# Tiles 0 and 1 of the experts taken into the last slots of the graph stage of a fused graph and mixture-of-experts kernel

## The edit

Normalisation moves from slot 10 to 9 of each group, routing from 16 to 15 (its second half and the mask now share slot 16), places from 19 to 17, so that the schedule ends with slot 59. The features are stored in two parts, of which the first holds what group 0 reads. The early table is built in two parts, for tiles 0 to 11 when three groups are placed (FIRST = 12) and for tiles 12 to 19 when four are, each spread over three slots, and in `xg` rather than in the arena. Tiles 0 and 1 are loaded ahead of the last group's stores, turned, scaled and split between slots 50 and 58, and layer 1 of tile 0 stands in slot 57. The late table is built in the steps of tiles 7 and 10 instead of between tiles 0 and 2. `keep_warm` has other counts. Output buffers move to the place of the features.

```diff
-U_SLOT = 10
-ROUTE_SLOT = 16
-PLACE_SLOT = 19
+U_SLOT = 9
+ROUTE_SLOT = 15
+PLACE_SLOT = 17
...
+    FIRST_GROUPS = EARLY_GROUPS - 1
+    FIRST = (2 * FIRST_GROUPS * GROUP * P - E * (TILE - 1)) // TILE // 2 * 2
...
-            sp.dma_start(feat_dram.rearrange("r (h l) -> h r l", l=LO),
-                         fparts[:, :, :, :].rearrange("p q f l -> p (q f) l")).then_inc(S["feat_kept"], 16)
-            load_x(1)
+            first = GROUP * P // LO
+            sp.dma_start(kept[0:first], parts[0:first]).then_inc(S["feat_kept"], 16)
             sp.wait_ge(S["feat_kept"], 16)
             sp.wait_ge(S["bias_moved"], 48)
             load_features(0)
+            sp.dma_start(kept[first:HI], parts[first:HI]).then_inc(S["feat_kept"], 16)
+            load_x(1)
+            sp.wait_ge(S["feat_kept"], 32)
             load_features(1)
...
             for g in range(GROUPS):
+                if g == GROUPS - 1:
+                    sp.wait_ge(S["early_table"], 1)
+                    for early_g in range(FIRST_GROUPS):
+                        sp.wait_ge(sent[early_g], 32 * GROUP)
+                    load_slot(0, 0)
+                    load_slot(1, 1)
...
-            sp.wait_ge(S["early_table"], 1)
-            for g in range(EARLY_GROUPS):
-                sp.wait_ge(sent[g], 32 * GROUP)
-            load_slot(0, 0)
-            load_slot(1, 1)
...
             for slot in range(LAST_SLOT):
+                if slot == TILES + 1:
+                    act.wait_ge(S["early_table"], 1)
+                    act.wait_ge(S["w1_in"], 16 * E)
+                    for s in range(2):
+                        e = act.value_load(slot_ei[0:1, s:s + 1], min_val=0, max_val=E - 1)
+                        high_weights(s, s, e)
+                    affine(0, 0)
+                if slot == TILES + 6:
+                    affine(1, 1)
+                    tanh(0, 0)
+                    tanh(1, 1)
...
+            def table_experts(first, end):
...
+                then(dve.tensor_tensor(early_a[:, 0:n, :], slot_no[:, 0:n].unsqueeze(2).to_broadcast(size),
                                        cum[:, 1, 4:4 + E].unsqueeze(1).to_broadcast(size), ALU.is_ge))
...
-            ROUTING = ((ROUTE_SLOT, route_first), (ROUTE_SLOT + 1, route_second), (ROUTE_SLOT + 2, route_mask),
-                       (PLACE_SLOT, route_places))
...
-                    if g == GROUPS - 2 and slot == GROUP * g + PLACE_SLOT:
-                        table_counts(early_fill)
+                    if slot == GROUP * g + ROUTE_SLOT:
+                        route_first(g)
+                    if slot == GROUP * g + ROUTE_SLOT + 1:
+                        route_second(g)
+                        route_mask(g)
+                    if slot == LAST_SLOT and g == 0:
+                        split_h(0, 0, 0)
+                        split_h(0, 0, 1)
+                    if slot == GROUP * g + PLACE_SLOT:
+                        route_places(g)
+                for groups, first, end in ((FIRST_GROUPS, 0, FIRST), (EARLY_GROUPS, FIRST, EARLY)):
+                    at = GROUP * (groups - 1) + PLACE_SLOT + 1
+                    if slot == at:
+                        dve.wait_ge(S["dest_ready"], groups)
+                        table_counts()
                         table_sums()
-                        table_rows(0, EARLY)
+                    if slot == at + 1:
+                        table_experts(first, end)
+                    if slot == at + 2:
+                        table_rows(first, end)
...
+                if slot in (TILES + 2, TILES + 4):
...
+                    low_weights(s, s, e)
+                    leads(s, s, 16)
+                if slot == TILES + 3:
+                    split_x(0, 0)
+                if slot == TILES + 7:
+                    split_x(1, 1)
+                    softmax(0, 0, 0)
+                    softmax(1, 1, 1)
...
-            late_counts()
-            late_sums()
-            for q in (0, 1):
-                expert_step(q, q, 16 * ((q + 1) // 2 + 1), experts, 0)
-            late_rows()
             dve.wait_ge(S["b2_in"], 16)
-            dve.wait_ge(sent[4], 32 * GROUP)
-            for q in (2, 3):
+            for q in (1, 2, 3):
                 expert_step(q, q, 16 * ((q + 1) // 2 + 1), experts, 0)
...
+                    expert_step(s, q, 64 * i + 32 + 16 * ((q + 1) // 2 + 1), experts, 4 * i + 2)
+                    if s == 7:
+                        late_counts()
+                        late_sums()
+                    if s == 10:
+                        late_rows()
...
-            keep_warm(150)
+            keep_warm(130)
...
                 if slot == TILES + 1:
                     pe.wait_ge(S["x1_ready"], TILES)
-                if slot > TILES:
-                    keep_warm(30 if slot == TILES + 1 else 10)
-                if slot == LAST_SLOT:
-                    keep_warm(50)
+                    turn_x(0, 0, 16)
+                    turn_x(1, 1, 16)
+                if TILES < slot < TILES + 8:
+                    keep_warm(20 if slot < TILES + 3 else 10)
+                if slot == TILES + 8:
+                    layer1(0, 0)
...
-            turn_x(0, 0, 16)
-            keep_warm(12)
-            turn_x(1, 1, 16)
-            keep_warm(60)
-            for q in range(4):
+            pe.wait_ge(S["logits_read"], GROUPS)
+            expert_step(1, 1, 32)
+            pe.wait_ge(S["dest_ready"], GROUPS)
+            for q in (2, 3):
```

More of the change, by code:

```diff
@@ L90, in gnn_ffn_kernel @@
     EARLY_GROUPS = GROUPS - 3
+    FIRST_GROUPS = EARLY_GROUPS - 1
+    FIRST = (2 * FIRST_GROUPS * GROUP * P - E * (TILE - 1)) // TILE // 2 * 2
     EARLY = (2 * EARLY_GROUPS * GROUP * P - E * (TILE - 1)) // TILE // 2 * 2
     assert SLOT_TILES - EARLY == 8 * SMALL + 4
-    assert SLOT_TILES % 8 == 0 and EARLY_GROUPS == RINGS - 1 and EARLY >= 4 + E
+    assert SLOT_TILES % 8 == 0 and EARLY_GROUPS == RINGS - 1 and EARLY >= 4 + E and 4 <= FIRST < EARLY
     with ExitStack() as ctx:
@@ L250, in gnn_ffn_kernel @@
         at_b2 = 2 * RW + 2 * KD * TILE
-        at_cmp = at_gt
+        at_cmp = at_feat + 8 * D
         assert at_b2 + E * D <= 4 * RW and RINGS == 5
-        at_y = at_b2 + E * D
-        assert at_y + 8 * D <= 5 * RW
+        at_y = at_feat
+        assert at_b2 >= 2 * RW + 2 * KD * TILE and at_b2 + E * D <= 4 * RW
         ybuf = view(at_y, 8 * D).rearrange("p (b h d) -> p b h d", b=4, h=2)
@@ L257, in gnn_ffn_kernel @@
         b2_bc = view(at_b2, E * D)
[L258 to L263, removed]
+        slot_f = view(at_cmp, SLOT_TILES)
+        same_e = view(at_cmp + SLOT_TILES, SLOT_TILES)
+        table = xg[:, :, :, :].rearrange("p b h r -> p (b h r)")
+        early_a = table[:, 0:EARLY * E].rearrange("p (s e) -> p s e", e=E)
+        early_b = table[:, EARLY * E:2 * EARLY * E].rearrange("p (s e) -> p s e", e=E)
+        early_f = table[:, 2 * EARLY * E:2 * EARLY * E + EARLY]
+        early_same = table[:, 2 * EARLY * E + EARLY:2 * EARLY * E + 2 * EARLY]
+        early_base = table[:, 2 * EARLY * E + 2 * EARLY:2 * EARLY * E + 2 * EARLY + E + 1]
+        at_late = at_cmp + 2 * SLOT_TILES
         LATE = SLOT_TILES - EARLY
@@ L399, in _ @@
                     load_x(RINGS)
[L402 to L407, removed]
             def load_slots(first, end):
@@ L414, in load_slots @@
                         load_slot(2 * i + b, b)
-            sp.wait_ge(S["early_table"], 1)
-            for g in range(EARLY_GROUPS):
-                sp.wait_ge(sent[g], 32 * GROUP)
-            load_slot(0, 0)
-            load_slot(1, 1)
-            sp.dma_start(b2_bc, b2.rearrange("e d -> (e d)").rearrange("(a n) -> a n", a=1).to_broadcast([P, E * D])).then_inc(S["b2_in"], 16)
+            for s in (2, 3):
+                sp.wait_ge(S["weight_ready"], s - 1)
+                sp.wait_ge(S["xt_ps"], s - 1)
+                load_slot(s, s % 2)
+                if s == 2:
+                    sp.wait_ge(sent[FIRST_GROUPS], 32 * GROUP)
+                    sp.dma_start(b2_bc, b2.rearrange("e d -> (e d)").rearrange("(a n) -> a n", a=1).to_broadcast([P, E * D])).then_inc(S["b2_in"], 16)
             sp.wait_ge(S["fill_ready"], 1)
             for e in range(E):
[L426 to L429, removed]
+                s = e + 2
+                if e >= 2:
+                    sp.wait_ge(S["weight_ready"], s - 1)
+                    sp.wait_ge(S["xt_ps"], s - 1)
+                    load_slot(s, s % 2)
                 row = sp.value_load(pad_at[0:1, e:e + 1], min_val=0, max_val=SPARE_AT - TILE)
@@ L434, in _ @@
             sp.wait_ge(S["late_table"], 1)
+            sp.wait_ge(sent[EARLY_GROUPS], 32 * GROUP)
             for g in range(GROUPS - 2, GROUPS):
@@ L613, in _, with affine, tanh, high_weights @@
             act.activation(fw[:, 6, :], fw[:, 9, :], ACT.Sqrt).then_inc(S["sqrt_out"], 1)
-            for slot in range(LAST_SLOT):
+            def affine(s, b, n=TILE):
+                act.wait_ge(S["xt_ps"], s + 1)
```

(166 more changed lines are left out.)

35 lines of the change are left out of this document (12 added, 23 removed).

## What the kernel has to compute

```python
deg = zeros(N).at[dst].add(1.0)              # 100000 edges, histogram
c = deg / (N - 1)
feats = concat([c*Wd+bd, (c*noise*0.1+c)*Wb+bb, 1/(c+1e-8)*Wc+bc, sqrt(c)*We+be], -1)
x = x + relu(feats @ W1 + b1) @ W2 + b2      # graph layer
xn = layernorm(layernorm(x)) * gamma + beta
logits = xn @ Wr + br
w, idx = softmax(top_k(logits, 2)), top_k_indices
for e in range(8):                           # experts, H = 512
    y += w_full[:, e] * (gelu(xn @ W1[e] + b1[e]) @ W2[e] + b2[e])
x = x + y
```

## Where the time went without the edit

| | |
|---|---|
| median of 3 runs | 574.06 us (572.42 to 578.04) |
| the profiled execution | 574.09 us, span in the profile 572.2 us |
| TensorE busy | 519.6 us, 91% of the span |
| VectorE busy | 465.8 us, 81% |
| ScalarE busy | 394.2 us, 69% |
| GpSimd busy | 321.7 us, 56% |
| chain that ended last | PE 60%, DVE 14%, POOL 10%, issue 7%, DMA 5% |

### One profiled run, no edit

The page is one execution under the profiler, slowest core; times in us unless marked ns, Lnnn a source line. Parts: engine busy times, 40 slices in busy tenths (PEclk is TensorE's granted clock), DMA queues, the critical chain, the costliest instruction groups (busy, mean ns, idle before and its releaser), DMA issues.

```text
span 572.2 us, 16082 instructions
## 1 busy us (share of the span) xinstructions
PE 519.6 (91%) x4773; PEld 491.2 (86%) x4774; DVE 465.8 (81%) x1207; ACT 394.2 (69%) x912; POOL 321.7 (56%) x305
## 2 busy tenths in 40 slices
PE   1679879999999886999999999999999999999991
PEld 1559876877778886999999999999999999999991
DVE  5999997677778779788888888788887887888870
ACT  3999602665566455587887887887887877877861
POOL 6001010037777774788888697545956644655675
PEclk9999879999999979799999999999999999999996
DMA  3930028259974472576665565534654553544544
GB/s 68 270 126 2 2 61 283 83 165 311 311 250 168 139 252 84 113 161 132 127 115 96 98 107 85 92 69 64 109 85 74 89 86 67 89 74 79 98 51 52
DMA packets 58190, 68.50 MB, mean 120 GB/s; under 512 B 12963, under 2 KB 44909, under 8 KB 58014
## 3 DMA queue, kind: packets, MB, share of 16 engines
q0 software_dynamic: 20736, 27.13, 27.6%
q1 hardware_dynamic: 37406, 40.78, 25.7%
HBM read 31.52 MB, written 36.34 MB: 119 GB/s over the span
## 4 chain that ended last, share of the span: by engine, by line
PE 60%; DVE 14%; POOL 10%; issue 7%; DMA 5%; ACT 1%; POOLq 1%; DVEq 0%; ACTq 0%; SPq 0%
POOL routed L526 9%; PE bank L1287 9%; PE bank L1288 9%; PE bank L1289 9%; PE bank L1306 7%; PE bank L1307 7%; PE bank L1305 7%; DVE arena L755 6%; PE bank L1274 4%; PE bank L1241 3%; PE bank L1207 2%; DMA out_dram<-arena,y_row 2%; DVE arena L759 2%; DMA xg<-routed 1%; DMA arena<-in_dst_dram 1%
## 5 line engine op out<-in xcount | busy, mean ns | idle before, releaser
L553 POOL DMA_INDIRECT out_dram<-arena,y_row x104 | 180.7, 1738 | 30.8 <-issue 28.1
L668 ACT ACTIVATE hbuf<-bank,b1cur 128x256 f32<-128x256 f32 (+1 forms) x224 | 97.8, 463 | 70.9 <-PE bank L1289 70.9
L526 POOL DMA_INDIRECT routed<-arena,dest x98 | 103.1, 1053 | 75.2 <-DVE dest L893 45.6
L1287 PE MATMUL bank<-xth,w1cur 128*128 128x256 f32 (+1 forms) x448 | 128.8, 288 | 9.1 <-DVE xtl L1044 9.1
L1289 PE MATMUL bank<-xth,w1cur 128*128 128x256 f32 (+1 forms) x448 | 127.7, 285 | 0.0
L1288 PE MATMUL bank<-xtl,w1cur 128*128 128x256 f32 (+1 forms) x448 | 127.6, 285 | 0.0
L1305 PE MATMUL bank<-w2h,hth 128*128 x432 | 126.1, 292 | 0.2 <-DVE htl L1055 0.2
L1306 PE MATMUL bank<-w2l,hth 128*128 x432 | 121.5, 281 | 0.0
L1307 PE MATMUL bank<-w2h,htl 128*128 x432 | 121.5, 281 | 0.0
L1287 PEld LDWEIGHTS bank<-xth,w1cur 128*128 128x128 f32 x448 | 86.7, 194 | 11.2 <-DVE xtl L1044 5.4
L1289 PEld LDWEIGHTS bank<-xth,w1cur 128*128 128x128 f32 x448 | 86.9, 194 | 0.0
(11 more groups left out here) (217 smaller groups left out, 922.6 us busy)
## 6 DMA issues: line engine op xcount, KB each, us to landing
xg<-routed SPq DMA_DIRECT2D x52, 259.0 KB
arena<-in_x_dram SPq DMA_DIRECT2D x6, 896.0 KB, 7.6
w2l<-in_L_ffn_W_dram SPq DMA_DIRECT2D x1, 4096.0 KB, 18.3
w1r<-in_L_ffn_W_dram SPq DMA_DIRECT2D x8, 512.0 KB, 5.7
out_dram<-arena SPq DMA_DIRECT2D x7, 512.0 KB, 5.4
routed<-pad_rows SPq DMA_DIRECT2D x9, 259.0 KB, 3.9
out_dram<-arena SPq DMA_DIRECT2D x6, 384.0 KB
out_dram<-arena,y_row POOLq DMA_INDIRECT x108
```

The lines of the kernel that those rows point to most:

```text
L526: pool.indirect_dma_start(out=routed[:, :], out_offset=bass.IndirectOffsetOnAxis(dest[0:rows, g % RINGS, k, j:j + 1], 0), in_=ring[g % RIN ...
L553: pool.indirect_dma_start(out=out[:, :], out_offset=bass.IndirectOffsetOnAxis(y_row[:, row, h:h + 1], 0), in_=ybuf[:, q, h, :], in_offset= ...
L668: act.activation(hbuf[:, b, m, 0:n], bank[2 + 2 * b + m // 2][:, (m % 2) * TILE:(m % 2) * TILE + n], ACT.Gelu, bias=b1cur[:, b, m:m + 1]). ...
L1287: pe.matmul(o, w1cur[:, b, 0, cols], xth[:, b, k, 0:n], start=(k == 0), stop=False)
```

## Timing with the edit

The edit cost 3.4% of the run time.

The changed kernel took 594.73 us, median of four runs (591.14 to 596.09), against 573.65 us before: a ratio of 1.0343 with a 95% interval of 1.0269 to 1.0418, so it is slower by 21.1 us. The profiled execution has a span of 591.5 us against 572.2 before.

The account below looks back on a forecast made before the run. The expert stage was taken as bound by TensorE, 98 to 100% busy, so an earlier tile 4 brings the end forward as much. Tile 4 some 17 us earlier, less 5 for the late table, about 12: 562 us, range 554 to 570.

Parts of the forecast that it names:

- The graph start, 1.4 us sooner: Before the graph stage: taking 20 of 150 filler products out moves the graph start forward by 1.4 us.
- Scattering starts near 117, and rows are there before the graph ends: Graph stage: places two slots of 1.8 us earlier; tiles 0 and 1 need 42 scatters, not 56, rows there near 170.
- The graph stage pays 3 us for the tables: VectorE in the graph stage: two tables of some 5 us among tiles with about 12 us of slack cost 3 us.
- The tables among the graph tiles: Graph stage: the two early tables built on VectorE between graph tiles, put at a cost of 3 us.
- Tile 4 comes some 17 us sooner, with the last graph tile near 182: Passage into the expert stage: graph ends near 182, first expert product near 194; tile 4 some 17 us earlier before late-table loss.
- The late table gives back 5 us: Expert stage: the late table, moved to tiles 7 and 10, loses about 5 us of the gain there.
- The way to the other side: Routing and tables delay additions 2 us or more per group, expert products still follow last routing: about 577 us; slower 0.06.

## Review

### Why the prediction was wrong

It forecast 562 us with a range of 554 to 570, and the kernel took 594.73. The main cause is the moved slots, which make TensorE wait for VectorE in the graph stage and lose its full clock. The stage's last tile was to come near 182 us and came at 206.59 us, 26.2 us later than before. Two runs put most of that on the slots: with normalisation, routing, mask and places back in slots 10, 16, 18 and 19 and all the rest of the change kept, the last tile came at 187.08 us and the kernel took 580.16 us; with nothing but the new slots, the kernel before took 601.1 us in the faster half of its executions instead of 573.9, a ratio of 1.047 (1.039 to 1.056).

- **The graph start, 1.4 us sooner.** Right in kind, smaller in size: the first tile was added 0.9 us sooner, at 89.06 us instead of 89.92. TensorE's first graph product did come 2.5 us sooner (85.40 against 87.92), but the addition waits for VectorE, which splits the last weights until 88.9 us.
- **Scattering starts near 117, and rows are there before the graph ends.** It started at 120.22 us instead of 121.74; two slots are 4.0 us at 14.2 us a group and not 3.6, but the slots themselves had grown longer, and the places of the first group waited 2.3 us. The second half held in kind: the 42nd scatter was issued at 175.81 us, and tiles 0 and 1 were loaded at 189.14 us, ahead of the last graph tile.
- **The graph stage pays 3 us for the tables. This is the step that failed.** It put the moved slots at nothing, and the stage lost 26.2 us. It looked at the sum of VectorE's work, which does fit, and not at where TensorE stands while VectorE does it. In the changed kernel refinement and the first half of the routing share a slot, the second half and the mask share the next, and the places come in the one after that. The graph pipeline is two tiles deep, so TensorE reaches the places before VectorE has written the mask, waits up to 2.4 us a group, and cannot take the next tile in the meantime. At full clock a group takes 16.8 us instead of 14.2. With only the places moved back to slot 19, the groups ahead of the tables took 14.5 and 14.6 us, so most of the 2.6 us is the wait at the places. Before, the places also stood one slot behind the mask, but with the mask in a slot of its own; with that pattern moved forward by one slot as a whole, such groups took 15.0 and 15.1 us and the wait was 0.4 us. So the fuller slots in front of the places count, not their number alone (both are single runs, and the groups named ran at full clock). By the Trainium skill (Trainium Architecture — The Big Picture, Inside one NeuronCore) each engine has its own instruction stream and meets the others only through semaphores; the trace agrees, with the tile behind the places held up by a semaphore that it does not need.
- **The clock was not in the sum.** Before, TensorE had the full clock throughout the graph stage and idled 1.8 us in it. After, it idled 15.3 us, its mean granted clock was 0.88, and 617 products took 102.23 us instead of 88.64 for 616. The 13.6 us are as much as the new waits themselves. Where such waits were missing the clock stayed: at 1.00 from 90 to 180 us before, and so too with the slots of before and the tables out of the graph stage; with the slots of before and the tables in it, it first fell in the window behind TensorE's first long wait for an addition (0.83 from 160 to 170 us). The busy time of such a stretch does not tell the outcome by itself, as the stretch from 150 to 160 us was just as busy and the clock stayed at 1.00 behind it.
- **The tables among the graph tiles.** With the slots of before, taking their arithmetic out of the graph slots moved the last tile from 187.08 to 179.40 us, so there they cost 7.7 us, not 3: TensorE had waited 5.5 us for additions that stood behind them on VectorE. In the changed kernel they lie in slots in which VectorE has less to do, and the group with the first of them took 17.4 us against 16.8 without; what the second costs there was not isolated, as the clock was low by then.
- **Tile 4 comes some 17 us sooner, with the last graph tile near 182.** That asks for some 35 us between the two. It took 37.1 us instead of the 54.1 of before, so this part of the change works nearly as meant. But it leans on the new slots: with those of before it took 43.8 us, and tile 4 came only 3.6 us sooner than before.
- **The late table gives back 5 us.** It cost 10.2 us: the two steps of TensorE with its blocks took 10.4 and 12.2 us where others take 6.15, 6.8 us of it waiting for VectorE and the rest at a lower clock. In the kernel with the slots of before it cost 8.8 us up to tile 17, and cut into 28 pieces still 6.4 us. VectorE has too little to spare in a step for most of that work to hide.

The way to the other side was named in the prediction: additions held up by 2 us or more in every group, and expert products that start behind the last routing as before, at 577 us, with a chance of 6% for slower. Its first half came true, as every group grew by 2.4 us or more, though through TensorE's wait at the places and not through the additions' own place on VectorE. Its second half did not: tile 0's first product ran at 221.40 us, ahead of the last mask at 224.98. The price was 18 us too small, and neither the slower clock (13.6 us in the graph stage) nor a late table that costs 10.2 us instead of 5 was named in it.

### What to carry to other kernels

In a static schedule over engines, a step that another engine feeds is put at least one slot behind the time at which its input is really written, which can be later than the slot that bears its name: here the places stood one slot behind the mask before and after, but after, that slot was fuller and the mask came late. Moving a step forward doesn't make its input sooner, it makes everything behind it on that engine wait. When slots are packed, look at each slot's work on each engine and not at the sum over the group. Where a stage keeps TensorE busy throughout and at full clock, a new microsecond of waiting may count about twice, as here (13.5 us of new waiting, 13.6 us of slower products), once for itself and once for the products that then run slower.

### What the runs showed of the hardware that was not expected

The clock fell behind waits that were all short. The changed kernel's waits for the mask were 2.4 us at most, yet windows of 10 us had granted clocks down to 0.59, and with only the places moved back one of them had 0.50. Groups of about equal work on TensorE (97 to 104 products) then differ in length: at the full clock the changed kernel's groups took 16.8 and 17.4 us, with lower clocks 19.7 to 21.2.
